# Selected keys by column groups, router steps moved a group later, and the next batch's quantisation moved among the experts, in a two-layer transformer kernel

### What does this kernel compute?

```
x = x + attn0(ln(x)) + fp4_ffn(ln(x))             # layer 0: silu attention; the FFN's input is quantised in blocks of 16
xn = ln(x)                                        # layer 1
scores = xn @ w_imp; idx = sort(top_k(scores, 32))
sel = xn[idx]                                     # 32 selected rows for each batch
ks = rope(sel @ w_selk)  (16 heads x 96);  vs = sel @ w_selv
a1 = causal_attn(q, k1, v1); a2 = attn(q, ks, vs); a3 = causal_attn(q, kw, vw)
out = (g0*a1 + g1*a2 + g2*a3) @ w_proj            # g = softmax of the mean of xn @ w_gate
p = softmax(xn @ router); fw = softmax of the two largest p, at their experts (8 experts)
moe = sum_e fw[:, e] * ((silu(xn @ gating_e) * (xn @ up_e)) @ down_e)
x = x + out + moe
```

### Which lines change?

The selected keys are computed by tokens (KQ): each group's 32 selected rows are the stationary tile, with the weights moving, and the four groups of heads write four bands of 32 partitions of a bank. VectorE copies that into a tile (cKQ), and three transposes (KS) turn it. SELT, KQ and KS are put between S, T0 and T1 of window (0, 0), and VS goes to window (0, 1). An entry of EXTRA now names the operation behind which it is put. The router's steps R9 to R18 go to windows (2, 0) and (3, 0) to (3, 3), and R5 stands earlier in its window. The front steps F3 to F19 go into VectorE's stream among the experts; XN is turned behind the gate and up products of expert 5 (counted from 0), in bank 7, and XQ ahead of the last down product. The loops over experts on VectorE, ScalarE and TensorE are written out, and TensorE waits ahead of the first down product for the readers of the end's first five results alone.

```diff
 }
 
 EXTRA = {
-    "pe": {(0, 0): "SELT KS VS", (3, 3): "XN"},
-    "dve": {(0, 0): "cSELT cVS gate", (1, 0): "R5", (1, 2): "R9", (1, 3): "R10", (2, 0): "R14", (2, 1): "R15", (2, 2): "R17",
-            (2, 3): "R18", (2, 4): "F3", (3, 0): "F8", (3, 1): "F11 F12", (3, 2): "F13 F14", (3, 3): "F15 F16 F17", (3, 4): "F18 F19"},
-    "act": {(0, 0): "cKS", (1, 1): "pexp", (1, 4): "wexp", (3, 3): "cXN"},
-    "pool": {(0, 0): "ropeS"},
+    "pe": {(0, 0): [("S", "SELT"), ("T0", "KQ"), ("T1", "KS")], (0, 1): [("T0", "VS")]},
+    "dve": {(0, 0): [("M1", "cSELT"), ("M3", "cKQ"), ("C0", "gate")], (0, 1): [("cKB", "cVS")],
+            (1, 0): [("C0", "R5")], (2, 0): [("C0", "R9 R10")], (3, 0): [("C0", "R14")], (3, 1): [("M3", "R15")],
+            (3, 2): [("M3", "R17")], (3, 3): [("C0", "R18")]},
+    "act": {(0, 0): [("E3", "cKS")], (1, 1): [("C1", "pexp")], (2, 1): [("C1", "wexp")]},
+    "pool": {(0, 0): [("", "ropeS")]},
 }
 START = {
     "pe": "XNT KA KB KRA KRB KN3 V3 CT QA QB QN KN1 V1 RANK",
...
     "pool": "ropeK ropeR",
 }
 END = {
-    "pe": "PV- REP1 REP0 AV2- PROJ XQ",
+    "pe": "PV- REP1 REP0 AV2- PROJ XN XQ",
     "dve": "rec mREP1 mREP0 cAV2- cPROJ",
-    "act": "cf cPV- cXQ",
+    "act": "cf cPV- cXN cXQ",
     "pool": "mix",
 }
 BY_WINDOW = "S PV cPV".split() + [k + str(r) for k in "METC" for r in range(GH)]
...
     for g in range(NG):
         for u in range(NW):
             out[g, u] = list(keys(ORDER[engine][u], g, u))
-            out[g, u] += [(x, g) for x in EXTRA[engine].get((g, u), "").split()]
-    out["end"] = list(keys(END[engine].replace("XQ", ""), NG, 0))
-    if "XQ" in END[engine]:
-        out["end"].append(("cXQ" if engine == "act" else "XQ", NG - 1))
+            for place, names in EXTRA[engine].get((g, u), ()):
+                n = [k[0] for k in out[g, u]].index(place) + 1 if place else 0
+                out[g, u][n:n] = [(x, g) for x in names.split()]
+    out["end"] = list(keys(END[engine], NG, 0))
+    for x in END[engine].split():
+        if x in ("XN", "XQ", "cXN", "cXQ"):
+            out["end"].insert(END[engine].split().index(x), (x, NG - 1))
     return out
 
 
...
         turn_q = kw_all[:, 1, 0:2, :]
         raw_r = lambda x: q1(1, x)
         ks_raw = hq[:, 2 * S:2 * S + 3 * P].rearrange("p (x n) -> p x n", x=3)
+        ks_tok = hq[:, 0:3 * P].rearrange("p (x n) -> p x n", x=3)
         ks_blk = sb("ks_blk", [P, 3 * NG, GH, KEEP])
         vs_blk = sb("vs_blk", [P, NG, GH * VH])
         p2 = sb("p2", [P, 512])
...
         STARTED = """exp_done ring_act x1_part dn_ready""".split()
 
         def use(key):
-            return bank[4 + USES.index(key) % 4]
+            return bank[7] if key[0] == "XN" else bank[4 + USES.index(key) % 4]
 
         def filled(key, b, also=None):
             n = max(USES.index(k) for k in (key, also) if k)
...
                     st.link(dve.tensor_copy(rank[:, :], ps[:, 0:TT]))
                     for tt in range(TT):
                         ins = dve.tensor_scalar(onehot[:, tt, :], iota, rank[:, tt:tt + 1], issel[:, tt:tt + 1], ALU.is_equal, ALU.mult)
+                elif kind == "cKQ":
+                    ins = dve.tensor_copy(ks_tok, ps[:, 0:3 * P].rearrange("p (x n) -> p x n", x=3))
                 elif kind == "cSELT":
                     ins = dve.tensor_copy(selT[:, :, :], bc(ps[:, 0:KEEP].rearrange("p (a k) -> p a k", a=1), [P, GH, KEEP]))
                 elif kind == "cVS":
...
                 copies(last[4], b, st, None)
                 dve.wait_ge(*read(("PROJ", NG - 1), b))
                 add_expert(0, 0)
-                with dve.Fori(1, E // 2) as e2:
-                    fuses(e2 * 2, 0)
-                    add_expert(e2 * 2 - 1, 1)
-                    fuses(e2 * 2 + 1, 1)
-                    add_expert(e2 * 2, 0)
+                for e in range(2, E):
+                    fuses(e, e % 2)
+                    add_expert(e - 1, 1 - e % 2)
+                    for i in {2: (3, 8), 3: (11, 12, 13), 4: (14, 15), 5: (16, 17), 6: (18, 19)}.get(e, ()):
+                        front(i, b + 1, fr)
                 add_expert(E - 1, 1)
 
 
...
                         act.activation(esg[:, f, :], bank[f][:, :], ACT.Silu).then_inc(s["esg_done"], 1)
 
                 last = OPS["act"]["end"]
-                assert [k[0] for k in last] == ["cf", "cPV", "cXQ"], last
+                assert [k[0] for k in last] == ["cf", "cPV", "cXN", "cXQ"], last
                 weights(NG - 1, b)
                 silu(0)
                 copies(last[1], b)
-                silu(1)
-                copies(last[2], b)
-                with act.Fori(2, E) as e:
+                for e in range(1, E):
                     silu(e)
+                    if e == 5:
+                        copies(last[2], b)
+                copies(last[3], b)
             act.wait_ge(s["x_in"], 16 * (B + 1))
 
 
...
                     after = after + [(f"T{r}", g, key[2]) for r in range(GH)] + [("V3" if key[2] < 2 else "V1", g)]
                 elif kind == "AV2":
                     after = after + [("TP2", g), ("VS", 0)]
-                elif kind in ("SELT", "KS"):
-                    after = after + [("RANK" if kind == "SELT" else "SELT", 0)]
+                elif kind in ("SELT", "KQ", "KS"):
+                    after = after + [({"SELT": "RANK", "KQ": "SELT", "KS": "KQ"}[kind], 0)]
                 for w in reads(after, b):
                     pe.wait_ge(*w)
                 heads = slice(g * GH, (g + 1) * GH)
...
                 elif kind == "SELT":
                     for tt in range(TT):
                         ins = mm(ps[:, 0:KEEP], xn[:, tt, :], onehot[:, tt, :], tt == 0, tt == TT - 1)
+                elif kind == "KQ":
+                    for n in range(NG):
+                        ins = mm(ps[n * KEEP:(n + 1) * KEEP, 0:3 * P], selT[:, 0, :],
+                                 wselk[:, :, n * GH:(n + 1) * GH, :].rearrange("p x h n -> p x (h n)"))
                 elif kind == "KS":
                     for x in range(3):
-                        for n in range(NG):
-                            at = (x * NG + n) * KEEP
-                            ins = mm(ps[:, at:at + KEEP], flat(wselk[:, x, n * GH:(n + 1) * GH, :]), selT[:, 0, :])
+                        ins = pe.transpose(ps[:, tile(x)], ks_tok[:, x, :], ident)
                 elif kind == "VS":
                     ins = mm(ps[:, :], flat(selT[:, :, :]), wselv[:, :])
                 elif kind == "S2":
...
                 for key in last[:4]:
                     fills(key, b)
                 gate_up(1, 1)
-                for key in last[4:]:
-                    fills(key, b)
-                for w in reads(last, b):
+                fills(last[4], b)
+                for w in reads(last[:5], b):
                     pe.wait_ge(*w)
-                down(0, 0)
-                with pe.Fori(1, E // 2) as e2:
-                    gate_up(e2 * 2, 0)
-                    down(e2 * 2 - 1, 1)
-                    gate_up(e2 * 2 + 1, 1)
-                    down(e2 * 2, 0)
+                for e in range(1, E):
+                    down(e - 1, 1 - e % 2)
+                    if e < E - 1:
+                        gate_up(e + 1, 1 - e % 2)
+                    if e == 4:
+                        fills(last[5], b)
+                fills(last[6], b)
                 down(E - 1, 1)
```

### What did one profiled run look like?

One profiled execution on the slowest core, in us unless ns is written; L12 is line 12 of the kernel. 1 busy time (PEld: TensorE's weight loads), 2 busy tenths in 40 slices (PEclk: granted clock), 3 DMA queues, 4 the chain that ended last, 5 costly groups with the idle time before them and its releaser, 6 DMA issues.

```text
span 1316.5 us, 29798 instructions
## 1 busy us (share of the span) xinstructions
PE 1137.7 (86%) x10369; PEld 761.7 (58%) x10369; DVE 865.2 (66%) x1970; ACT 602.2 (46%) x1700; POOL 365.0 (28%) x289
## 2 busy tenths in 40 slices
PE   3759999988967999988987699998897689999888
PEld 2426675765633677666554466766564357676655
DVE  6774668765576476786466657777647656687764
ACT  2623655553352455455235256545524426554541
POOL 2343353200034514500003363340003334523000
PEclk9878999999976899899998699989998869998999
DMA  8500000001200000000110000000021000000002
GB/s 134 114 0 9 1 2 2 2 2 39 68 1 8 2 2 2 2 2 1 57 50 1 8 2 2 1 2 1 10 64 35 1 8 2 2 2 1 2 21 60
DMA packets 45307, 24.02 MB, mean 18 GB/s; under 512 B 20704, under 2 KB 43560, under 8 KB 45136
## 3 DMA queue, kind: packets, MB, share of 16 engines
q1 hardware_dynamic: 40880, 20.31, 6.7%
q10 hardware_dynamic: 4272, 1.70, 0.5%
HBM read 20.93 MB, written 1.40 MB: 17 GB/s over the span
## 4 chain that ended last, share of the span: by engine, by line
PE 48%; issue 32%; DVE 14%; POOL 2%; DMA 2%; ACT 1%; DVEq 1%; SPq 0%; POOLq 0%; ACTq 0%
PE bank L1209 38%; PE bank L1256 8%; DVE probT L703 2%; DVE arena L903 2%; DMA bias<-ext_dram 1%; DVE rk L824 1%; PE bank L1317 1%; DVE nmax L771 1%; DVE rk L825 1%; POOL qy L562 1%; POOL og L553 1%; POOL og L555 1%; DVE rs L619 0%; PE bank L1311 0%; DVE rs L618 0%
## 5 line engine op out<-in xcount | busy, mean ns | idle before, releaser
L1091 ACT ACTIVATE prob<-bank,nmax 128x128 f32<-128x128 f32 (+3 forms) x512 | 263.4, 529 | 114.5 <-DVE nmax L771 66.1
L1209 PE MATMUL bank<-arena 32*128 32x384 f32 (+3 forms) x3328 | 272.2, 465 | 24.9 <-DVE arena L903 22.4
L771 DVE TENSOR_REDUCE nmax<-bank 128x1 f32<-128x128 f32 (+2 forms) x384 | 171.9, 505 | 109.8 <-PE bank L1209 107.8
L1209 PEld LDWEIGHTS bank<-arena 32*128 32x128 f32 x3328 | 156.2, 196 | 119.6 <-issue 54.6
L1256 PE MATMUL bank<-cst,prob 128*128 128x128 f32 x1280 | 180.8, 283 | 24.0 <-ACT prob L1091 19.1
L1047 ACT ACTIVATE probT<-bank 128x512 f32<-128x512 f32 x176 | 101.8, 599 | 173.8 <-PE bank L1256 173.8
L1256 PEld LDWEIGHTS bank<-cst,prob 128*128 128x128 f32 x1280 | 146.4, 144 | 55.5 <-ACT prob L1091 40.5
L553 POOL TENSOR_TENSOR og<-og 128x512 f32<-128x512 f32 x16 | 20.2, 1266 | 443.5 <-DVE og L729 267.4
L1209 PE MATMUL bank<-xnT,wexp 128*128 128x512 f32 x256 | 115.6, 594 | 0.5
L1209 PE MATMUL bank<-probT,arena 128*32 128x128 f32 x2560 | 93.3, 290 | 16.6 <-DVE probT L703 16.6
L703 DVE COPY probT<-bank 128x512 f32<-128x512 f32 x144 | 95.8, 684 | 17.7 <-PE bank L1256 17.7
(11 more groups left out here) (267 smaller groups left out, 1745.5 us busy)
## 6 DMA issues: line engine op xcount, KB each, us to landing
wexp<-L_ffn_kernel_gating_EDF SPq DMA_DIRECT2D x32, 128.0 KB, 2.2
wexp<-L_ffn_kernel_up_EDF SPq DMA_DIRECT2D x32, 128.0 KB, 2.2
wexp<-L_ffn_kernel_down_EFD SPq DMA_DIRECT2D x32, 128.0 KB, 2.1
bias<-ext_dram SPq DMA_DIRECT2D x8, 256.0 KB, 10.6
xs<-x_next ACTq DMA_DIRECT2D x4, 256.0 KB, 2.7
out<-x SPq DMA_DIRECT2D x4, 256.0 KB, 3.7
wwink<-L_attn_w_wink SPq DMA_DIRECT2D x3, 256.0 KB, 4.5
wselk<-L_attn_w_selk SPq DMA_DIRECT2D x3, 256.0 KB, 4.6
```

The source lines that it names most:

```text
L771: ins = dve.tensor_reduce(nmax[:, r, k:k + 1], bank[r][:, c0:c0 + w], AX_X, ALU.max, negate=True)
L1091: ins = act.activation(prob[:, r, c0:c0 + w], bank[r][:, c0:c0 + w], ACT.Exp, bias=nmax[:, r, k:k + 1], accum_out=sums[:, g % 2, a, q, r:r ...
L1209: return pe.matmul(out, l, r, start=start, stop=stop, skip_group_check=True)
```

### What were the times without the change?

| | us |
|---|---|
| time, median of 3 (lowest to highest) | 1319.22 (1317.01 to 1319.35) |
| the profiled execution's own time | 1318.2 |
| span of its trace | 1316.5 |
| TensorE matmul busy | 1137.7 (86%) |
| TensorE weight load busy | 761.7 (58%) |
| VectorE busy | 865.2 (66%) |
| ScalarE busy | 602.2 (46%) |
| GpSimd busy | 365.0 (28%) |

### What did the forecast say?

TensorE was taken to set the pace in layer 1. Savings of 4.3, 3 and 5.5 us less 0.3 lost made 12.5 us a batch, 50 us in four: 1269 us predicted, range 1254 to 1286.

### Did it help?

The kernel now needs 3.7% less time.

The changed kernel takes 1268.88 us in the median (1266.33 to 1272.08), against 1318.12 us of the kernel before in the same comparison: a ratio of 0.9627, with a 95% interval of 0.9602 to 0.9653. The forecast was 1269 us.

What follows compares the result with a forecast made beforehand.

Steps and rivals of the forecast that it cites:

- Group 2: Layer 1: router comparisons slowed beside GpSimd ahead of the next maxima move away; 51.30 us falls to about 47, 4.3 saved.
- Group 3: Layer 1: front steps that held up maxima (a 3.35 us wait) go, shorter router steps come; 3 us saved.
- Group 0: Layer 1: selected keys fall from 4.61 to under 2 us, SELT fills a wait, VS leaves the window; 5.5 us saved.
- Experts: Some 9 us of front steps fit VectorE's rest; transposes add about 1 us to TensorE, against a shorter wait; 0.3 us lost.
- The rival in which the front steps delay each expert's product: Among the experts: this holds up next gate products by the full 9 us; 2.7 us a batch lost, 1330 us; slower: 0.04.

### Why was the prediction right, and where its terms were wrong?

The kernel went from 1318 to 1268.9 us; the forecast was 1269, from 12.5 us saved in each of four batches. The traces show 12.6 us. That the total agrees to a microsecond is luck: two groups gained more than forecast and one less (+0.7, +1.4 and -2.2 us a batch), and group 0 alone differs by 3 us from batch to batch (52.74 to 55.74).

- **Group 2: 4.3 us forecast, 4.98 measured.** The largest single cause, 4 x 4.98 = 20 us. The prediction said that the router's comparisons were slow because GpSimd worked beside them, and held up the next maxima. That was right: with the comparisons alone put back to the window's end the kernel took 1284.7 us instead of 1268.9, with most of them at 1.3 us; put in the same window but ahead of two copies (1.2 us earlier), while GpSimd still rests, they took 0.22 us each and the kernel 1264.3 us. The Trainium skill's GPSIMD Engine Reference (8. Key points) says that GpSimd shares its SBUF interfaces with VectorE and contends with VectorE's instructions that have two SBUF inputs or run in a 2-port mode; these comparisons have two, and the trace agrees, 0.22 us against 1.28 to 1.31. The maxima's delay is half of the loss: window (2, 1) took 12.40 us before, against 9.89 for the same window of group 1. The other half lay in window (2, 2), 12.13 us against 9.85, where TensorE ran at half clock behind that delay, which the prediction did not count apart (the line has the stretch and its length, the busy us of TensorE, its weight loads, VectorE, ScalarE and GpSimd, then the granted clock, 0.50, and DMA):

```profile
548.90:555.00 6.10, 6.01 (x46) 3.70 (x50) 3.31 (x10) 1.68 (x8) 2.52 (x3) 0.50 0.01 3
```

  With the comparisons put back the delay came back whole (12.50 us), but window (2, 2) took 10.86 us in three batches and 9.29 in the fourth; so 3.3 of the 4.98 us returned, 13 of the 20 us.
- **Group 3: 3 us forecast, 4.37 measured.** The term was too small. The prediction counted one window, in which TensorE waited 3.35 us behind maxima that front steps held up. That wait fell to 2.07 us, but in three of four batches TensorE still ran at half clock behind it, so that window (3, 1) went from 10.16 us to 10.54 to 10.60, and to 8.98 in one batch. The gain lies in three other places, from first maxima to first maxima: window (3, 0) became shorter by 1.67 us, window (3, 3) by 1.40 (a wait of TensorE of 2.47 us in window (3, 4) became 1.50), and window (3, 4) by 1.32, where the last two front steps stood ahead of the reciprocal that ends the group. With the front steps alone moved, group 3 fell by 4.4 us and the kernel to 1304.0 us. In window (3, 0) the front steps too ran beside GpSimd; VectorE and GpSimd before, in the second batch:

```profile
583.43 1.25 DVE L653 TENSOR_SCALAR rs<-rs 128x4 int32<-128x4 int32 x1
...
584.91 1.13 DVE L657 TENSOR_TENSOR rs<-rs 128x4 f32<-128x4 f32 x1
586.36 2.08 DVE L771 TENSOR_REDUCE nmax<-bank 128x1 f32<-128x384 f32 x6
```

```profile
583.39 1.26 POOL L553 TENSOR_TENSOR og<-og 128x512 f32<-128x512 f32 x1 [23.27 <-DVE og L729]
584.73 1.29 POOL L555 TENSOR_TENSOR og<-og 128x512 f32<-128x512 f32 x1
```

  The steps at 583.43 and 584.91 take 1.25 and 1.13 us, and the next maxima stand behind them; among the experts they take 0.17 and 0.16 us.
- **Group 0: 5.5 us forecast, 3.27 measured.** This step failed. The prediction took it as a gain that the product of the selected values (VS) leaves window (0, 0), and counted nothing for the place where it went. At the end of window (0, 1) it takes its result bank only once ScalarE has copied the turned probabilities that were there, a wait of 1.83 us, then runs for 1.13 us, and nothing of it is covered: 12.85 us from that window's first maxima to the next, against 9.88 before, in three of four batches. Window (0, 0) itself fell by 7.3 us (14.60 to 7.29); of that VS took 3.0 back, and stretches at the lower clock another 1.1 on the mean (ahead of the first maxima, and behind VS in the third batch). With VS put behind the scores of window (0, 2), where TensorE has work during that copy, group 0 took 51.0 us, a saving of 6.1 us a batch, and the kernel 1252.9 us.
- **Experts: 0.3 us lost forecast, 0.1 measured** for all that lies outside the groups. The prediction said that VectorE has room there and that TensorE sets the pace. In the second batch the stretch from the first product to the last addition took 45.07 us before and 45.28 after, with 8.8 us more of VectorE's work in it. The rival in which the front steps delay each expert's product, with 1330 us, falls.
- **The clock.** The prediction gave no term to it. The same scores come in two lengths, and so do whole groups. Windows of the changed kernel, in the same columns: scores of window (0, 0) in the second and the first batch, then of window (0, 2) in the second and the third:

```profile
410.80:416.60 5.80, 5.80 (x30) 2.29 (x29) 1.11 (x6) 0.00 (x0) 0.00 (x0) 0.51 0.16 45
102.40:107.20 4.80, 4.80 (x30) 2.13 (x31) 1.11 (x6) 0.00 (x0) 0.00 (x0) 0.64 0.18 55
433.50:437.00 3.50, 3.50 (x55) 2.95 (x55) 0.98 (x2) 0.00 (x0) 3.34 (x4) 1.00 0.00 0
740.20:745.30 5.10, 5.10 (x54) 4.20 (x54) 0.90 (x2) 0.00 (x0) 3.77 (x4) 0.67 0.00 0
```

These stretches are 5.80 us long at 0.51 and 4.80 at 0.64 (shares of 2.4 GHz: the first is nearly all at 1.2 GHz), and 3.50 at 1.00 or 5.10 at 0.67 behind the same wait of 1.83 us. The Trainium skill's page TensorE: Matmul & The Clock Gate (Part 1) says that the array runs at 1.2 GHz by default and at 2.4 GHz once it has been busy; the trace agrees as to the two levels, and shows that this wait of 1.83 us amid dense work is at times followed by the lower one, and at times not. What a part of this change is worth alone moves with it: the selected keys alone saved 3.6 us in group 0, but an unchanged group 3 took 2.7 us more, at a clock of 0.89 instead of 0.96, and the kernel 1311.4 us. What decides where the lower clock falls stays open.

The main cause of the 49 us is thus VectorE's small steps taken out of the way of the maxima: the comparisons that ran beside GpSimd, with the half clock behind them (20 us in four batches, of which 13 came back in that group when they alone were put back), and the front steps of group 3 (17 us, all of it there when they alone were moved); the early selected keys bring 13 us, and brought 24 in the run with VS in a covered place.

### What carries over to other kernels?

A moved operation has a price where it lands: before counting its leaving as a gain, look up what its result buffer's last reader is at the new place, and put it behind work that covers that reader (here 16 us lay in one product's place, 11 of them in the group itself). Small vector instructions belong where GpSimd rests; steps of 0.2 us took up to 1.3 us beside it here, a tensor_scalar with a single tensor input among them. An engine that is busy for half of a stretch, while another sets its pace, takes the next batch's preparation almost for nothing (here 0.1 to 0.5 us a batch) if each piece fits into the idle time of the turn that it is put into (here at most 2.6 us of steps for an expert that left 2.7 us).

### What was not expected of the hardware?

- A comparison of 64 elements beside GpSimd takes either 0.21 or 1.28 to 1.31 us, next to GpSimd instructions of 1.27 us. In the trace of the kernel before, each stretched one ends 0.08 us behind the end of a GpSimd instruction, and the short ones among them run where GpSimd pauses: in the second batch a comparison ran from 541.86 to 543.16 us beside a GpSimd instruction that ended at 543.08, the next one took 0.21 us in GpSimd's pause from 543.08 to 543.16, and the one after it ended at 544.51, behind a GpSimd instruction that ended at 544.43. So by the trace a comparison waits for the end of a GpSimd instruction rather than running slower throughout.
- Stage times that otherwise repeat to 0.1 us from batch to batch jump by steps of 1.2 to 1.7 us (group 3: 40.08 or 41.65; from the first maxima of window (0, 1) to those of (0, 2): 12.85 or 14.53), with TensorE's granted clock. Which of the two a batch gets changed with edits in other groups; what decides it stays open.
- The column groups gave 0.85 us for four products of 384 columns on 32 stationary columns each, against 2.76 us for the twelve products of 32 columns. The Trainium skill's page TensorEngine Tiling (Array Packing), When to Use Tiling, says that a stationary side of 32 columns allows four-fold column tiling; the traces show 3.2 times between these two forms, both at a granted clock of 1.00, and 2.0 times with the three transposes that the first one needs (1.40 us). The two differ in their weight loads as well.
